# An attention stage behind an MoE: order of down products, group statistics and value products

### What does this kernel compute?

```python
def _layernorm(x, axis=-1, eps=1e-05):
    m = jnp.mean(x, axis=axis, keepdims=True)
    v = jnp.var(x, axis=axis, keepdims=True)
    return (x - m) / jnp.sqrt(v + eps)
...
    # _L0_ffn_ref and _L2_ffn_ref: routed experts, weighted, plus a shared one
    g = jnp.einsum('td,edf->etf', x, w_gate)
    u = jnp.einsum('td,edf->etf', x, w_up)
    f_all = jnp.einsum('etf,efd->ted', jax.nn.silu(g) * u, w_down)
    picked = jnp.take_along_axis(f_all, topk_idx[:, :, None], axis=1)
    y = jnp.sum(picked * topk_w[:, :, None], axis=1).reshape(B, S, D)
    y = y + _glu_mlp(hidden_states, ws_gate, ws_up, ws_down)
...
    # _L1_xattn_ref and _L3_xattn_ref: keys and values from the context
    scores = jnp.einsum('bshe,bthe->bhst', qh, kh) / sqrt(8)
    attn = jax.nn.softmax(scores, axis=-1)
    out = jnp.einsum('bhst,bthd->bshd', attn, vh).reshape(B, S, E)
    return out @ Wo.T
...
    x = x + _L0_ffn_ref(_layernorm(x, axis=-1), ...)
    x = x + _L1_xattn_ref(_layernorm(x, axis=-1), ctx_1024, ctx_1024, ...)
    ...
    x = x + _L2_ffn_ref(_layernorm(x, axis=-1), ...)
    x = x + _L3_xattn_ref(_layernorm(x, axis=-1), ctx_1024, ...)
```

### What does the change do?

TensorE does the last two groups of eight down products earlier: the first of them between the turns of tiles 0 and 1, the second between the first query products and the first scores. VectorE adds the second group's output and takes its statistics ahead of the first maxima; before, the addition came behind the first maxima and the statistics behind the second. In the second turn of the loop (tile 1), TensorE does the query products of tile 3 and the value products of tile 0 ahead of the turn of tile 4, the fifth tile.

```diff
@@ VectorE, attention, body
                         row_max(T, 1)
-                    if a > 0 and T.first:
-                        stats_group(layer, 1)
                     if T.has(4) and not T.first:
@@ VectorE, attention, begin
                 def begin(last_add):
                     norm_x(Tile(0), 2)
+                    last_add()
+                    if a > 0:
+                        stats_group(layer, 1)
                     row_max(Tile(0))
-                    last_add()
@@ TensorE, attention, body
+                    value_first = a > 0 and T.t == 1
+                    if value_first:
+                        q(T, 2)
+                        pv(T, 0, -1)
+                        pv(T, 1, -1)
                     if T.has(3):
                         xt(T, 3)
-                    if T.has(2):
+                    if T.has(2) and not value_first:
                         q(T, 2)
                     if T.has(-2):
                         ot(T, -2)
-                    if T.has(-1):
+                    if T.has(-1) and not value_first:
                         pv(T, 0, -1)
                         pv(T, 1, -1)
@@ TensorE, attention, first
-                def first():
+                def first(down_before_last=None, down_last=None):
                     xt(Tile(0))
+                    if a > 0:
+                        down_before_last()
                     xt(Tile(0), 1)
                     q(Tile(0))
                     if a > 0:
+                        down_last()
                         m = moes[a - 1]
@@ TensorE, moe, run
-                    attention_first()
-                    down(last - 1)
-                    down(last)
+                    attention_first(lambda: down(last - 1), lambda: down(last))
```

### Where does the old version spend its time?

How to read it: one execution, slowest core, us unless ns; L and a number is a source line. 1 busy time by engine, 2 the same in 40 slices (tenths; PEclk the granted TensorE clock), 3 DMA queues, 4 the chain that set the end, 5 groups by cost and what they waited for, 6 DMA issues and landing times.

```text
span 425.5 us, 8819 instructions
## 1 busy us (share of the span) xinstructions
PE 353.9 (83%) x2973; PEld 238.2 (56%) x2978; DVE 287.1 (67%) x805; ACT 205.7 (48%) x418; POOL 175.9 (41%) x329
## 2 busy tenths in 40 slices
PE   5699978988879976966999986989998899868855
PEld 4365645556656554436998443846655556554343
DVE  3568875669578766688753678755373878858763
ACT  2356554353255552796304875144223355554585
POOL 3536741429454621034042055635276566524000
PEclk9899996999699998986999989799999999989985
DMA  6780000431000000000000000047280000000001
GB/s 161 212 183 2 2 2 2 100 63 36 3 2 2 2 2 1 2 0 0 2 2 0 2 0 2 2 84 114 41 151 7 1 2 4 1 3 0 0 2 51
DMA packets 20249, 13.26 MB, mean 31 GB/s; under 512 B 8409, under 2 KB 17006, under 8 KB 20206
## 3 DMA queue, kind: packets, MB, share of 16 engines
q1 hardware_dynamic: 20206, 12.70, 14.1%
HBM read 5.88 MB, written 0.52 MB: 15 GB/s over the span
## 4 chain that ended last, share of the span: by engine, by line
PE 56%; DVE 17%; ACT 12%; issue 7%; POOL 3%; DMA 2%; SPq 1%; DVEq 0%; ACTq 0%; POOLq 0%
PE bank_nat L1830 6%; PE bank_nat L1856 6%; PE bank L1874 5%; PE bank_nat L2012 5%; PE bank_nat L2013 5%; ACT arena L753 4%; PE bank_nat L1721 4%; PE bank L2024 3%; POOL h_rstd L634 2%; PE bank_skq L2024 2%; PE bank L1818 1%; DVE q_tok_max L1524 1%; PE bank L1810 1%; PE bank_nat L2110 1%; DMA w_by_row<-w_top_t 1%
## 5 line engine op out<-in xcount | busy, mean ns | idle before, releaser
L1524 DVE TENSOR_REDUCE q_tok_max<-bank_nat 128x8 f32<-128x1024 f32 x48 | 56.5, 1218 | 13.6 <-PE bank_nat L1830 13.5
L597 POOL TENSOR_TENSOR arena<-arena,w_by_row 128x512 f32<-128x512 f32 x24 | 31.2, 1304 | 30.0 <-DVE arena L1661 14.2
L837 ACT ACTIVATE arena<-bank_nat 128x512 f32<-128x512 f32 x28 | 16.7, 597 | 43.0 <-PE bank_nat L2013 42.9
L1830 PE MATMUL bank_nat<-arena,q_feat 32*128 32x512 f32 x192 | 29.3, 678 | 8.6 <-ACT arena L753 6.4
L1661 DVE TENSOR_TENSOR arena<-arena,bank_nat 128x512 f32<-128x512 f32 x24 | 16.5, 687 | 27.8 <-ACT arena L837 22.0
L1721 PE MATMUL bank_nat<-ident 128*128 128x128 f32 x212 | 29.5, 304 | 2.3 <-POOL warm L473 2.3
L753 ACT ACTIVATE arena<-bank_nat 128x1024 f32<-128x1024 f32 x24 | 24.6, 1023 | 12.2 <-PE bank_skq L1856 12.2
L1721 PEld LDWEIGHTS bank_nat<-ident 128*128 128x128 f32 x212 | 28.7, 220 | 2.7 <-POOL warm L473 2.3
L2012 PE MATMUL bank_nat<-xn_group_feat,w_gate 128*128 128x512 f32 x56 | 30.2, 621 | 0.0
L2013 PE MATMUL bank_nat<-xn_group_feat,w_up 128*128 128x512 f32 x56 | 29.5, 609 | 0.0
L1856 PE MATMUL bank_nat<-arena 32*128 32x256 f32 x192 | 27.2, 399 | 1.9 <-DVE q_tok_max L1524 1.9
(11 more groups left out here) (346 smaller groups left out, 905.4 us busy)
## 6 DMA issues: line engine op xcount, KB each, us to landing
w_by_row<-w_top_t SPq DMA_DIRECT2D x24, 256.0 KB, 4.6
x_res<-in_x_dram SPq DMA_DIRECT2D x2, 256.0 KB, 2.9
ctx_tok<-in_ctx_dram SPq DMA_DIRECT2D x2, 256.0 KB, 3.5
t_nat<-in_L_ffn_w_dram SPq DMA_DIRECT2D x2, 256.0 KB
w_gate<-in_L_ffn_Wg_dram SPq DMA_DIRECT2D x1, 512.0 KB, 4.1
w_up<-in_L_ffn_Wu_dram SPq DMA_DIRECT2D x1, 512.0 KB, 5.0
w_down<-in_L_ffn_Wd_dram SPq DMA_DIRECT2D x1, 512.0 KB, 4.2
w_gate<-in_L_ffn_w_gate_dram SPq DMA_DIRECT2D x1, 256.0 KB, 3.3
```

The costliest lines, as they stand in the source:

```text
L597: g.tensor_tensor(H[:, Q % 2, :], HU[:, r % 2, :], WB[:, r % WB_SLOTS, :], ALU.mult).then_inc(S["h_ready"], 1)
L1524: v.tensor_reduce(top, sc, AX.X, ALU.max).then_inc(S["max_ready"], 1)
L1830: mm(B[i][:, :], QT[rows, k, :], KM[rows, k].rearrange("p j k -> p (j k)"), start=True, stop=True).then_inc(S["s_done"], 1)
```

### How fast was the old version?

| what | value |
|---|---|
| time, median of 3 runs | 422.99 us (422.03 to 426.69) |
| time of the profiled execution | 427.33 us |
| its span | 425.5 us |
| mean granted TensorE clock | 0.931 |
| TensorE products busy | 353.9 us (83%) |
| VectorE busy | 287.1 us (67%) |
| ScalarE busy | 205.7 us (48%) |
| GpSimd busy | 175.9 us (41%) |
| chain of work that ended last: TensorE, VectorE, ScalarE | 56%, 17%, 12% |

### Faster or slower?

Change in run time: +1.3%.

The changed kernel took 430.72 us (median of 4 executions, 430.39 to 431.38), beside 424.53 us (4 executions) for the kernel before: a ratio of 1.0128, 95% interval 1.0074 to 1.0183. Ratios are estimated from executions run side by side, without those over 1.5% above the fastest of their kernel, and so differ a little from the quotient of the medians, which is 1.0146 here. The forecast was 422.2 us, range 418.5 to 426.5. The time lies outside the range, and on the slower side.

A forecast was written before the change was run, and what follows sets the result against it. No engine is full: TensorE, VectorE and ScalarE wait for each other in turn. 423.0 - 2.5 - 0.3 = 420.2 us without clock losses; about one clock fall, not fully priced, gives 422.2 us, range 418.5 to 426.5.

The forecast's parts named there:

- VectorE's first maxima start about 1.1 us later: Second transition: addition (0.69 us) and statistics (0.86 and 0.38 us) now go ahead of the first maxima, delaying them 1.1 us.
- this comes back at the third maxima: Second transition: the same 1.1 us is regained at the third maxima, since rstd is then long there.
- the second transition gains 0.3 us net: Second transition: the 1.1 us delay comes back, and value products ahead of the fifth turn give some 0.3 us more.
- the first transition gains 2.5 us: First transition: moved products hold the clock, the first turn comes 1.1 us earlier, and with the catch-up 2.5 us is saved.
- the sum may start from 423.0 us: Whole kernel: the savings of 2.5 and 0.3 us are subtracted from 423.0 us.
- The prediction's time without clock losses: Whole kernel: 423.0 - 2.5 - 0.3 = 420.2 us if no new clock fall comes.
- TensorE's idle time of 2.3 us before the first turn could cost the clock: Both transitions: TensorE has nothing where it had down products; a fall there would cost about 2.5 us.
- about one such fall, not fully priced, is the likeliest case: Gaps before the first turn of both transitions: about one clock fall, below its full 2.5 us, giving 422.2 us.
- The rival of the forecast, both falls for 426 us: Both transitions lose the clock and the first keeps its old loss as well: 426 us; no chance of its own given.

### Why was the prediction wrong?

The main cause of the slower time is TensorE's clock. With the down products moved ahead of the scores and the addition and statistics ahead of the first maxima, TensorE stands idle for 2.63 us before the first turn in both transitions. Its granted clock then falls from 1.00 to 0.50 at the end of that gap, in every one of the three traces that keep both gaps in full (the changed kernel twice, and once with warm-up products at the end of the attention). With eight useless warm-up products in each gap, and nothing else altered, the kernel took 423.69 us instead of 430.72 and 428.47 us (ratios to before 0.9982 against 1.0128 and 1.0113). With only the first gap filled it took 427.62 us (ratio 1.0075).

That filling the gaps brings the time back is shown; that all of it is lost in them is not. Between the traced executions with both gaps and with both filled, which end 7.75 us apart, the two transitions hold 2.5 us, and 3.8 us lie in a stage that neither the change nor the filling touches. And between the profiled executions of the kernel before and the changed one, spans of 425.5 and 429.0 us, the transitions cancel: the first took 1.0 us less, the second 1.1 us more, and the quantised stage 3.1 us more. Whether, and how, the time of later stages hangs on the gaps stays open.

- **The prediction said that VectorE's first maxima start about 1.1 us later, and that this comes back at the third maxima.** Right. Counted from ScalarE's first evacuation of the second transition, the first maxima moved from 3.30 to 4.34 us. With the gaps filled, the third maxima start at 13.52 us, against 13.49 before.
- **That the second transition gains 0.3 us net.** The direction was right with the clock held, the size was not: 15.49 us with the gaps filled against 15.58 before, or 0.09 us. In the changed kernel it lost 1.1 us (16.69); with the clock held by the filled gap that loss was gone. What the earlier value products of this transition give by themselves was measured by no run.
- **That the first transition gains 2.5 us because the moved products fill the thin stretch in which the clock fell.** This step failed. The fall of the kernel before (scores 2.09 us, down products 3.42 us) was taken as a fixed cost. Against that one execution the gain is nearly as forecast: with the gap filled the transition took 16.61 us instead of 18.94, and the first turn of the maxima came 7.84 us after its start instead of 8.99. But in the same order, with warm-up products added only about 50 us later, at the end of the attention, the clock held, the transition took 16.15 us and the first turn came after 6.26 us. Against that execution the new order, with its gap filled, is 0.46 us slower, not faster. One reason is in the timeline: eight down products now stand ahead of the second turned tile and wait 0.86 us for GpSimd's product, and that tile's turn comes 2.14 us after the first one instead of 1.30.
- **That the sum may start from 423.0 us.** Failed too. The 2.5 us was read from a traced execution that took 427.33 us and was subtracted from a median of 422.99 us of three, two of which took 422.03 and 422.99 us. The kernel before later spread from 421.83 to 431.51 us over 44 executions. A loss seen in a long execution can't be taken off the time of a short one. From 427.33 us the same sum gives 424.5 us before any new fall. The prediction's time without clock losses was 420.2 us; with both gaps filled the kernel took 423.69 us, so these two steps together are about 3.5 of the 8.5 us by which the forecast was too low.
- **That TensorE's idle time of 2.3 us before the first turn could cost the clock, and that about one such fall, not fully priced, is the likeliest case.** The mechanism was right, the number of falls and the price of one were not. The gap was 2.63 us, and the clock fell in both transitions, not in one. The prediction priced a fall at 2.5 us and counted 2.0 us for it. Measured against the transitions with filled gaps, a fall cost 0.8 to 1.3 us in the first transition, 1.0 to 1.2 in the second, and 3.8 us once, when it lasted 10.2 us instead of 3.4. Both falls together cost 1.7 to 2.5 us in the three traces that have both, close to what was counted for one: two errors that nearly cancel, which is luck. The rival of the forecast, both falls for 426 us, came nearer, and it still lacked what the clock did in later stages.
- **What the forecast put at nothing: the clock in stages that the diff does not touch.** This is the largest part of the miss, about 4.5 us of the 8.5: what is left over after the 3.5 us above and 0.5 us for the falls. In the traced execution at 430.85 us, the quantised stage took 3.1 us more than before (16.27 against 13.14 us, from the last output evacuation of the attention to the fourth of the up products), as the clock was low for 13.7 us there instead of 3.4. In a second execution of the same kernel it was low for 6.8 us and that stage took 13.69 us. With no low clock there it took 12.49 us. The kernel before had a low stretch there as well; how much of its length the change brings was not settled. No kernel isolated it: it was absent with the first gap filled and nothing added near it, and also with warm-up products added near it and no gap filled.

The Trainium skill, "TensorE: Matmul & The Clock Gate", section "The HAM clock gate (the 'warmup' mystery)", says that TensorE's clock has two levels, 1.2 and 2.4 GHz, set by how busy the engine was lately, and that what the gate watches runs on its own time and is not reset when a kernel starts, so that one kernel differs from execution to execution. The traces agree: 0.50 and 1.00 are the only levels, two executions in one order had the fall and had it not (18.94 and 16.15 us), and the time of the kernel before, unaltered, spread from 421.83 to 428.60 us even without its five longest executions. That this spread comes from the clock alone no run here shows.

### What carries over to other kernels?

Work that costs nothing because it runs beside another engine's work may be what holds TensorE's clock. Before it is moved away from a wait, look at what TensorE has left in that wait, and if it is nothing, count a fall of the clock in every such place, or leave a few warm-up products there and measure with and without. And take the loss of a traced execution off that execution's time only: where the executions of the kernel before lie 5 us and more apart, a low clock seen in one trace is a draw, not a cost that a change can be credited with removing.

### What did the runs show that was not expected?

- A gap of 2.63 us was followed by low clocks of different length: 3.4 us six times, in the three traces with both gaps, and 10.2 us once (329.5 to 339.7 us, with only the first gap filled), although TensorE was busy for 0.71 to 1.00 of nearly every microsecond in it. The time at 0.50 is thus not a fixed price for a gap.
- A gap of 0.85 us in place of 2.63 was enough for the clock to hold in three of three filled transitions, and one of 1.85 us, with the statistics put back behind the second maxima, was followed by falls in two of two.
- Eight useless products of 0.24 us each, 1.95 us of TensorE's time in each transition, made the kernel about 5 to 7 us faster, and the traced execution with them had no low clock from 22 to 182 us. For the first 22 us its profile prints 1.00 as well, but the scores at 16.54 us took 2.09 us there, as they do at 0.50: the length of a known product is a check on the printed clock. The executions with them spread over 4.7 us (422.44 to 427.14), those of the kernel before over 9.7.
